# A vision tower's attention on one core: four heads' scores per entry on four PSUM banks, weighted values in the shared bank, and a new order of each engine's work

### What does this kernel compute?

```python
h = tok(x)                                      # 196 patches of each image, LayerNorm over 768, then to 192
qkv = layernorm(h) @ qkv_weight.T               # 12 heads of 16
q = layer_norm_per_head(q) * 16 ** -0.5
k = layer_norm_per_head(k)
attn = softmax(einsum('bhnd,bhmd->bhnm', q, k))
h = h + einsum('bhnm,bhmd->bhnd', attn, v) @ proj_weight.T
h = h + ffn(layernorm(h))                       # the expert with the largest gate score, for the whole image
```

### Which lines change?

The scores of four heads are one entry of eight matmuls on four banks, three entries an image where there were six. The weighted values no longer have banks of their own: they go to the shared bank W, so each group waits until the group before it has been turned out of the bank, and the first group of an image until the residual of the image before has been read. All five engines have a new order. The loop is entered one step earlier, and the last six steps are no longer steps of the loop's order but lists of their own for each engine, with the preparation of the experts' weights placed in them (and VectorE's part of it cut in two). Before, that preparation was tied to entries of certain images. The diff, cut to its core; the lists for the last six steps go on for 19 (SyncE), 33 (GpSimd), 130 (ScalarE), 170 (VectorE) and 105 (TensorE) entries.

```diff
@@ -214,8 +214,7 @@
         bank = [ctx.enter_context(nc.psum_tensor(f"bank{n}", [128, 512], F32)) for n in range(6)]
         YZ = ctx.enter_context(nc.psum_tensor("bank67", [128, 2, 512], F32))
         bank += [YZ[:, 0], YZ[:, 1]]
-        S = bank[0:2]
-        O = bank[2:4]
+        S = bank[0:4]
         W = bank[4]
         X, Y, Z = bank[5:8]
         Y16, Z16 = Y.bitcast(F16), Z.bitcast(F16)
...
         weights_in = sem("weights_in")
@@ -326,11 +319,12 @@
 
         CONSTS = 5
         WEIGHTS, LATER_WEIGHTS = 5, 2 * HEADS + 1
-        BLANKS = 8
-        LEAD_IN, LAG = 6, 2
+        BLANKS = 6
+        LEAD_IN, LAG = 7, 2
         assert B % 4 == 0
 
 
+        DRAIN = 6
         TURNS = (B - 12) // 4
         TURNS_2 = (B - 8) // 4
 
@@ -341,7 +335,7 @@
             with engine.Fori(0, TURNS) as turn:
                 for n in range(4):
                     step(Image(engine, engine.snap(turn * 4 + (n + 4)), n))
-            for n in range(B - 8, B + LAG):
+            for n in range(B - 8, B - DRAIN):
                 step(Image(engine, n, n % 4))
 
         def over_images_2(engine, step):
...
@@ -691,7 +731,7 @@
                 wait(act, scores_ready[h // 2], im.upto(d))
 
                 wait(act, o_ready[h // 4], im.upto(d - 1))
-                last = act.activation(prob[h], S[h % 2][0:T, 0:2 * G], ACT.Exp, scale=HD ** 0.5 / (S_QK * S_QK))
+                last = act.activation(prob[h], S[h % 4][0:T, 0:2 * G], ACT.Exp, scale=HD ** 0.5 / (S_QK * S_QK))
                 if h % 2 == 1:
                     last.then_inc(prob_ready[h // 2], 1)
 
...
 
             def step(im):
-                root_tokens(im, 1)
-                sum_squares(im, 2)
-                add_rows(im, 3)
                 shift_normed_tokens(im, 1)
                 root_normed_tokens(im, 1)
-                add_cols(im, 3)
                 root_h1(im, -2)
-                add_own(im, 3)
+                add_cols(im, 5)
+                sum_squares(im, 3)
+                root_tokens(im, 2)
+                add_own(im, 5)
+                add_rows(im, 6)
 
             over_images(pool, step)
+
+            last = Image(pool, B - 1, (B - 1) % 4)
+            shift_normed_tokens(last, -4)
+            root_normed_tokens(last, -4)
...
 
             def step(im):
-                exps(im, -1, 10)
-                exps(im, -1, 11)
-                high_y(im, 1)
-                keys(im, 0, 1)
-                exps(im, 0, 0)
-                exps(im, 0, 1)
-                square_qk(im, 1, 0)
-                square_qk(im, 1, 1)
-                exps(im, 0, 2)
-                exps(im, 0, 3)
-                exps(im, 0, 4)
-                exps(im, 0, 5)
-                values(im, 1)
-                exps(im, 0, 6)
                 exps(im, 0, 7)
-                high_a(im, -1)
-                norm_h1(im, -2)
+                high_y2(im, -2)
+                high_qk(im, 1, 1)
                 high_qk(im, 1, 0)
-                high_qk(im, 1, 1)
                 exps(im, 0, 8)
                 exps(im, 0, 9)
-                square_x(im, 3)
                 keys(im, 1, 0)
-                high_y2(im, -2)
+                exps(im, 0, 10)
+                exps(im, 0, 11)
+                high_y(im, 2)
+                keys(im, 1, 1)
+                square_x(im, 4)
+                exps(im, 1, 0)
+                square_qk(im, 2, 0)
+                square_qk(im, 2, 1)
+                exps(im, 1, 1)
+                exps(im, 1, 2)
+                exps(im, 1, 3)
+                values(im, 2)
+                high_a(im, 0)
+                exps(im, 1, 4)
+                norm_h1(im, -1)
+                exps(im, 1, 5)
+                exps(im, 1, 6)
 
             over_images(act, step)
+
+            last = Image(act, B - 1, (B - 1) % 4)
+            high_y2(last, -7)
+            high_qk(last, -4, 1)
+            exps(last, -5, 7)
...
@@ -816,11 +982,9 @@
                 dve.memset(val[s], 0.0).then_inc(blanks_ready, 1)
             for blank in (q_st, k_st):
                 dve.memset(blank, 0.0).then_inc(blanks_ready, 1)
-            dve.wait_ge(blanks_ready, BLANKS - 4)
+            dve.wait_ge(blanks_ready, BLANKS - 2)
             for s in range(2):
                 dve.memset(val[s][:, :, :, HD:HD + 1], 1.0).then_inc(blanks_ready, 1)
-            for s in range(2):
-                dve.memset(O[s][:, G:BLOCKS * 32], 1.0).then_inc(blanks_ready, 1)
 
             def set_rows():
 
...
 
             def step(im):
-                low_qk(im, 1, 0)
+                root_qk(im, 1, 5)
+                root_qk(im, 1, 6)
+                low_a(im, -1)
+                root_qk(im, 1, 7)
+                root_qk(im, 1, 8)
+                turn_a(im, -1)
+                root_qk(im, 1, 9)
+                root_qk(im, 1, 10)
+                norm_qk(im, 1, 1)
+                norm_qk(im, 1, 0)
+                low_y2(im, -2)
                 low_qk(im, 1, 1)
                 token_stats(im, 2)
+                low_qk(im, 1, 0)
+                residual(im, -1)
+                tokens(im, 2)
                 queries(im, 1, 0)
-                turn_a(im, -1)
-                tokens(im, 2)
-                low_y2(im, -2)
+                turn_o(im, 0, 0)
+                stats_h1(im, -1)
+                low_y(im, 2)
+                stats_tokens(im, 2)
                 queries(im, 1, 1)
                 turn_o(im, 0, 1)
-                turn_o(im, 0, 0)
-                low_y(im, 2)
-                residual(im, -1)
-                stats_tokens(im, 2)
                 sum_qk(im, 2, 0)
                 sum_qk(im, 2, 1)
                 root_qk(im, 2, 0)
+                turn_o(im, 0, 2)
                 root_qk(im, 2, 1)
-                stats_h1(im, -1)
+                norm_attn(im, 0)
                 root_qk(im, 2, 2)
                 root_qk(im, 2, 3)
-                turn_o(im, 0, 2)
                 root_qk(im, 2, 4)
-                norm_attn(im, 0)
-                root_qk(im, 2, 5)
-                root_qk(im, 2, 6)
-                root_qk(im, 2, 7)
-                root_qk(im, 2, 8)
-                root_qk(im, 2, 9)
-                root_qk(im, 2, 10)
-                norm_qk(im, 2, 0)
-                norm_qk(im, 2, 1)
-                low_a(im, 0)
 
             prepare_weights()
             dve.wait_ge(patch_weights_ready, 1)
             dve.wait_ge(blanks_ready, BLANKS)
             over_images(dve, step)
+
+            last = Image(dve, B - 1, (B - 1) % 4)
+            low_a(last, -6)
+            root_qk(last, -4, 5)
+            root_qk(last, -4, 6)
...
@@ -1304,21 +1638,22 @@
                 last.then_inc(stack_T[r], 1)
 
             @of_image
-            def scores(im, d, pair):
+            def scores(im, d, g):
 
                 s = im.slot(d)
-                first = 2 * pair
-                if first % 6 == 0:
-                    wait(pe, q_ready[first // 6], im.upto(d))
-                    wait(pe, k_ready[first // 6], im.upto(d))
-
-                wait(pe, prob_ready[(pair - 1) % (HEADS // 2)], im.upto(d if pair else d - 1))
-                for k in range(2):
-                    for h in (first, first + 1):
-                        rows = slice(64 * (h % 2), 64 * (h % 2) + 64)
-                        last = pe.matmul(S[h % 2][0:T, k * G:(k + 1) * G], kT[s][rows, pair, k * T:(k + 1) * T],
-                                         qT[s][rows, pair, :], start=True, stop=True)
-                last.then_inc(scores_ready[pair], 1)
+                for r in ((0,), (0, 1), (1,))[g]:
+                    wait(pe, q_ready[r], im.upto(d))
+                    wait(pe, k_ready[r], im.upto(d))
+
+                for pair in (2 * g - 2, 2 * g - 1):
+                    wait(pe, prob_ready[pair % (HEADS // 2)], im.upto(d if g else d - 1))
+                for pair in (2 * g, 2 * g + 1):
+                    for k in range(2):
+                        for h in (2 * pair, 2 * pair + 1):
+                            rows = slice(64 * (h % 2), 64 * (h % 2) + 64)
+                            last = pe.matmul(S[h % 4][0:T, k * G:(k + 1) * G], kT[s][rows, pair, k * T:(k + 1) * T],
+                                             qT[s][rows, pair, :], start=True, stop=True)
+                    last.then_inc(scores_ready[pair], 1)
 
             @of_image
             def weigh(im, d, g):
@@ -1328,13 +1663,11 @@
                 wait(pe, prob_ready[2 * g + 1], im.upto(d))
                 wait(pe, v_ready, im.upto(d))
 
-                if g == 2:
-                    wait(pe, o_out[0], im.upto(d))
-                elif g == 0:
-                    wait(pe, o_out[1], im.upto(d - 1))
+                if g:
+                    wait(pe, o_out[g - 1], im.upto(d))
                 else:
-                    wait(pe, o_out[2], im.upto(d - 1))
-                dst = o_bank(s, g)
+                    wait(pe, h1_ready, im.upto(d - 1))
+                dst = W
                 for k in range(2):
                     for q in range(4):
```

(325 more changed lines are left out.)

196 lines of the change are left out of this document (167 added, 29 removed).

### What does the profiler show before the change?

How to read it: one execution, slowest core, us unless ns; L and a number is a source line. 1 busy time by engine, 2 the same in 40 slices (tenths; PEclk the granted TensorE clock), 3 DMA queues, 4 the chain that set the end, 5 groups by cost and what they waited for, 6 DMA issues and landing times.

```text
span 1424.6 us, 44447 instructions
## 1 busy us (share of the span) xinstructions
PE 1331.8 (93%) x14888; PEld 1118.2 (78%) x14888; DVE 1165.7 (82%) x3393; ACT 1034.0 (73%) x2377; POOL 845.5 (59%) x914
## 2 busy tenths in 40 slices
PE   5899999999999999999999999998639999999998
PEld 3677777777777777777777777776439999999998
DVE  5688888888888888888888888887757777777776
ACT  1578888888888888888888888886625555555554
POOL 6788888888888888888888888884100000000000
PEclk8899999999999999999999999998759999999999
DMA  6243323324224233233233233231112232333332
GB/s 189 74 132 121 115 92 126 105 92 133 97 94 137 92 100 131 92 109 122 92 115 116 92 123 108 93 106 58 60 52 71 82 91 81 90 84 87 87 85 76
DMA packets 76575, 142.66 MB, mean 100 GB/s; under 512 B 10887, under 2 KB 59241, under 8 KB 76491
## 3 DMA queue, kind: packets, MB, share of 16 engines
q1 hardware_dynamic: 76524, 142.02, 31.7%
HBM read 109.86 MB, written 32.11 MB: 100 GB/s over the span
## 4 chain that ended last, share of the span: by engine, by line
PE 59%; DVE 19%; issue 8%; ACT 6%; POOL 1%; DVEq 0%; DMA 0%; ACTq 0%; SPq 0%; POOLq 0%
PE bank L1212 18%; PE bank L1439 13%; PE bank L1302 6%; PE bank L1355 5%; PE bank L1341 5%; PE bank L1240 4%; ACT arena L661 4%; PE bank L1319 3%; PE bank L1263 3%; DVE arena L887 2%; DVE bank L939 2%; DVE bank L971 2%; DVE bank L1009 2%; DVE arena L962 2%; ACT arena L648 2%
## 5 line engine op out<-in xcount | busy, mean ns | idle before, releaser
L1212 PE MATMUL bank<-arena 128*128 128x196 f16 (+3 forms) x3200 | 381.3, 266 | 6.7 <-DMA arena<-y_scratch 3.5
L694 ACT ACTIVATE arena<-bank 98x392 f32<-98x392 f32 x768 | 341.5, 503 | 47.0 <-PE bank L1319 46.5
L1212 PEld LDWEIGHTS bank<-arena 128*128 128x128 f16 (+2 forms) x3200 | 298.6, 109 | 38.3 <-issue 5.6
L1240 PE MATMUL bank<-arena 128*98 128x193 f32 x1536 | 282.3, 333 | 5.3 <-ACT arena L675 3.9
L1240 PEld LDWEIGHTS bank<-arena 128*98 128x98 f32 x1536 | 242.9, 165 | 24.7 <-issue 14.2
L1439 PE MATMUL bank<-arena 128*98 128x192 f16 x2304 | 221.0, 246 | 0.0
L1439 PEld LDWEIGHTS bank<-arena 128*98 128x98 f16 x2304 | 198.8, 124 | 0.0
L531 POOL TENSOR_TENSOR arena<-arena 128x1260 f32<-128x1260 f32 x64 | 182.8, 2856 | 7.3 <-DMA arena<-in_own 7.3
L782 ACT ACTIVATE arena<-arena 128x392 f16<-128x392 f32 x192 | 101.8, 530 | 104.0 <-PE bank L1439 103.9
L550 POOL TENSOR_TENSOR arena<-arena 128x1176 f32<-128x1176 f32 x64 | 172.2, 2690 | 0.4
L1341 PE MATMUL bank<-arena 98*32 98x196 f32 x3072 | 156.5, 336 | 2.5 <-issue 2.5
(11 more groups left out here) (119 smaller groups left out, 2235.4 us busy)
## 6 DMA issues: line engine op xcount, KB each, us to landing
arena<-in_opposite SPq DMA_DIRECT2D x64, 675.0 KB, 4.1
arena<-in_own SPq DMA_DIRECT2D x64, 588.0 KB, 5.4
h_scratch<-arena SPq DMA_DIRECT2D x64, 147.0 KB
arena<-h_scratch SPq DMA_DIRECT2D x64, 147.0 KB
out<-arena SPq DMA_DIRECT2D x64, 147.0 KB
y_scratch<-arena SPq DMA_DIRECT2D x128, 49.0 KB, 4.5
y_scratch<-arena SPq DMA_DIRECT2D x64, 98.0 KB, 4.2
arena<-y_scratch SPq DMA_DIRECT2D x64, 98.0 KB, 2.5
```

The source lines that it names most:

```text
L694: last = act.activation(prob[h], S[h % 2][0:T, 0:2 * G], ACT.Exp, scale=HD ** 0.5 / (S_QK * S_QK))
L1212: last = pe.matmul(dst, left(x_half, w_half, chunk, slice(0, rows)), right(x_half, w_half, chunk, slice(0, rows)), start=(n == 0), stop=(n ...
L1240: last = pe.matmul(X[0:T, j * (D + 1):(j + 1) * (D + 1)], xcat[s][:, c, j * T:(j + 1) * T], tok_full[:, c], start=(c == 0), stop=(c == CB ...
```

### How long did it take before?

| what | before |
|---|---|
| device time, median of 3 (lowest to highest) | 1428.28 us (1422.89 to 1429.99) |
| the profiled execution's own time, and its span | 1426.43 us, 1424.6 us |
| TensorE busy, whole span | 1331.8 us (93%) |
| VectorE, ScalarE, GpSimd busy | 1165.7, 1034.0, 845.5 us |
| busy in 500 to 800 us, of 300 us: TensorE, VectorE, ScalarE, GpSimd | 291.98, 262.05, 255.76, 259.68 us |
| the same in 975 to 1000 us, of 25 us | 22.01, 19.92, 13.71, 6.78 us |
| the same in 1000 to 1025 us, of 25 us | 17.38, 17.07, 17.99, 2.11 us |
| granted TensorE clock in 500:800, 950:975, 975:1000, 1000:1025 | 1.00, 0.97, 0.76, 0.80 |
| first turn of queries and keys of an image (L1302) starts at | 911.49, 926.61, 941.69, 956.79, 974.05, 997.45, 1014.24 us |

### What was predicted before the run?

The prediction took a loop through three engines around banks Y and Z to set the pace. From 1428 us it added 9 us for a longer loop and took off 17 us at the stage's end: 1420 us, between 1405 and 1435 us.

### What happened to the run time?

| | before | after |
|---|---|---|
| device time, median of 6 runs | 1425.59 us (1422.89 to 1429.99) | 1418.21 us (1415.15 to 1419.88) |
| span of the profiled execution | 1424.6 us | 1416.3 us |
| TensorE, VectorE, ScalarE, GpSimd busy | 1331.8, 1165.7, 1034.0, 845.5 us | 1310.4, 1147.1, 1028.8, 851.9 us |
| granted TensorE clock, 20 to 80 us | 0.86 | 0.67 |

The account below looks back on a forecast made before the run.

Parts of the forecast that it names:

- a loop around the banks of queries and keys sets the pace: Steady step: a loop through three engines around banks Y and Z, not TensorE's 97% busy time, sets 15.1 us an image.
- TensorE's part of the loop shorter by 0.84 us: TensorE's order: turned output and projection leave (0.52 + 1.19 us), a second group of weighted values enters (0.87 us).
- the merged score entry: TensorE: the three score entries saved shorten only its own work, which is not what ends last; no size given.
- VectorE's part longer by 1.1 us: VectorE: residual statistics leave (0.86 us), attention's low part and turn enter (0.50 + 0.87 us); loop grows 0.1 to 0.3 us.
- The token statistics between the two splits: VectorE's order: token statistics, about 0.6 us with gaps, now stand between two splits that the turn both needs.
- the shared bank adds no waits: Bank W: groups waiting on the turn of the group before find that turn already made.
- The end gives back 17 us: Stage end: own lists and moved experts' preparation return most of 12 us, plus about 5 us of the last two images' drain.
- The other side that I named: Loop grows 0.35 us an image with bank W waits, end returns only 10 us: 1438 us; slower by over 0.5% given 0.17.

### Why the prediction hit the time, and where its steps failed

The forecast was 1420 us with 1405 to 1435 us, and 1418.2 us was measured. The time and the direction were right, but of the terms one had the wrong sign, one was missing and one was nearly twice too large. That they cancelled was luck.

**The main cause of the outcome.** The kernel gains in the steady state and at the end and gives most of it back at the start. The steady step became 0.33 us shorter (15.14 to 14.81 us, 18.5 us over 57 images), because in the loop around the banks of queries and keys, which sets the pace, TensorE's part shrank by 0.77 us while VectorE's grew by only 0.40 us. The end of the first stage and what follows it became 9.1 us shorter, by the lists for the last six steps. The start became 19.4 us longer. With GpSimd's sums one image less ahead and the first rows loaded ahead of the weights the kernel took 1406.8 us, 11.5 us less than the changed one, at the same pace.

**That a loop around the banks of queries and keys sets the pace: right, as run on the changed kernel.** Eight score products done twice inside that loop made each image 0.34 us longer (1437.5 us), and eight others done twice beside it cost nothing (1416.8 us). How the 0.33 us of the step split between the engines is read from the rows of one step each; no run undid the order of one engine alone.

**TensorE's part of the loop shorter by 0.84 us: right, 0.77 us measured, though in part by luck.** The projection and the turned output left it, a group of weighted values came in. Counted from start to start these made 1.02, 0.45 and 0.80 us, so 0.67 us less, not the 0.84 us that the durations gave. The rest comes from the merged score entry, which I had left out of the loop as work that isn't last. One of the three stands inside it: eight score products take 0.47 us to the next instruction, and the two pairs that stood there took 0.30 us each, 0.13 us more together. By this estimate separate pairs again would cost 0.13 us an image inside the loop. The 0.26 us outside would fit into the spare time there, since 0.34 us of added work cost nothing. That was not run.

**VectorE's part longer by 1.1 us, so that the loop grows by 0.1 to 0.3 us: wrong, and this is the step that failed.** It grew by 0.40 us, and the loop shrank by 0.37 us in the step read. I had added whole durations of entries that now stand between eleven small steps, each of which waits for the result of the one before. In the rows a step that waits starts 0.25 us after its forerunner, but an entry that needs nothing from it starts after 0.12 us, while the forerunner's record still runs. So the low part of the attention, 0.49 us long, cost 0.29 us (two root steps around it lie 0.54 us apart instead of 0.25), its turn, 0.87 us long, cost 0.66 us (0.91 instead of 0.25), and the statistics that left gave back 0.75 us (1.00 instead of 0.25): together +0.20, not +0.51 us. The token statistics between the two splits cost about as little: from the start of the first norm step to the end of the last split it was 2.88 us before and 3.10 us after, +0.22 us and not +0.6. So here waiting for a result costs about 0.13 us. The Trainium skill ("VectorE: DVE Perf Modes", section "The DRAIN you can't avoid") says that the next op starts only when the pipeline has emptied, and that one which isn't held starts earlier. The start after 0.12 us, ahead of the end of a record of 0.22 us, agrees with the second part. The page's own chained copies took the same time with and without a semaphore between them; for the small steps here the measurement decides.

**That the shared bank adds no waits: right for the steady step.** None of the three groups of weighted values waits there. In the last images, where TensorE has little else to do, single groups wait 0.62 us for the turn out of the bank.

**The end gives back 17 us: right in sign, 9.1 us measured.** What was mis-sized is the kernel that the lists start from. Without them, the new order alone ends the stage worse than the old one did: from the 58th to the 64th projection it takes 104.6 us, where the kernel before takes 98.3 and the changed one 92.7 us. That kernel, with the loop's order to the end, took 1433.8 us, so the lists are worth 15.6 us, of which the spans show 11.9 us before the last projection and 2.8 us behind it. Its waits of 4.53 and 4.34 us around the experts' preparation are gone with the lists. Behind the last projection the preparation of the third expert on VectorE (4.9 us before) no longer stands between the last residual and its statistics.

**The start: not in the sum at all, 19.4 us.** That the loop is entered one step earlier was in the diff, and so was that GpSimd sums rows six images ahead instead of three, and columns and own values five instead of three. I read them as steady order only. While the pipeline fills, such a lead delays the first image by its full work, 7.7 us of GpSimd for each image: with the lead shorter by one image the first turn of tokens on TensorE came 7.7 us earlier, and with the first rows loaded ahead of the weights 2.8 us earlier. Of the 18.3 us at that turn 7.7 us are then left, the size of one more image of lead; that was not isolated, and the deeper order of the other engines is not ruled out for it. In the whole time the shorter lead was worth 7.6 us and the loads 3.9 us, but not all of the 7.6 us belong to the start: 3.8 us reached the first projection, as a slow clock took some of the gain back (one patch product at 3.85 us instead of 2.18), and 2.3 us came at the end of the stage, where kernels with the same order differ by as much. Delaying the sums in GpSimd's order alone, with the rows loaded first, made the kernel 29 us slower (1447.1 us). ScalarE squares them at a fixed place ahead of nearer work, and waited 2.40 us for them there in the step read. The other side that I named, a loop longer by 0.35 us with waits on the shared bank, did not come; what really worked against the change was the start.

### What carries over to other kernels?

Work out a steady step from start-to-start distances in the trace, and give an entry that is put between dependent small steps its duration less the gap that it fills. Then count the start and the end separately: how many images each engine works ahead may cost nothing in the steady state and still delays the first image while the pipeline fills, and an order that is better in the steady state can be worse at the end. Before crediting an engine's smaller work with a gain, add the same work once inside the loop suspected and once beside it.

### What did the hardware show that I had not expected?

On GpSimd the same fold of squares took 1.94 us beside VectorE's work on the weights and 1.42 us with VectorE idle, and the second fold 1.36 and 0.60 us. From the timelines of GpSimd and VectorE in the kernel with one image less ahead:

```profile
24.62 1.94 POOL L605 TENSOR_TENSOR arena<-arena 128x588 f32<-128x588 f32 x1
...
26.64 1.36 POOL L607 TENSOR_TENSOR arena<-arena 128x196 f32<-128x196 f32 x1
...
36.69 1.42 POOL L605 TENSOR_TENSOR arena<-arena 128x588 f32<-128x588 f32 x1
38.19 0.60 POOL L607 TENSOR_TENSOR arena<-arena 128x196 f32<-128x196 f32 x1
```
```profile
23.43 1.84 DVE L1035 TENSOR_SCALAR arena<-arena 128x1152 f16<-128x1152 f32 x1
...
25.59 1.28 DVE L1038 TENSOR_SCALAR arena<-arena 64x576 f16<-64x576 f32 x1
26.80 0.74 DVE L1039 SCALAR_TENSOR_TENSOR arena<-arena 128x576 f16<-128x576 f32 x1
27.55 1.06 DVE L1040 SCALAR_TENSOR_TENSOR arena<-arena 64x576 f16<-64x576 f32 x1
```

The Trainium skill ("SBUF — State Buffer", section "SBUF: two separate sides") says that VectorE and GpSimd share one pair of ports, which one instruction holds whole while the other blocks; on VectorE's side it names instructions in a 2-port mode or with two inputs from SBUF, the on-chip memory. The longer GpSimd records beside these VectorE rows agree with it, but no run here isolates it, and no row shows in which mode the conversions ran.
